# Four edits to a graph network layer stack on one core: two long softmax scans, a Newton step for the reciprocal, earlier search fetches, and a root product made before the aggregate is known

## The chip, the cores and the metric

The kernel runs on one core of one Trainium2 chip. The metric is the device time of one execution in microseconds; three executions of the kernel before took 6968.34 to 6971.14 us, with a median of 6968.39 us.

## The reference

Four graph layers run over the same 3125 nodes (16 features each) and 103125 edges sorted by destination; after each one `x = layernorm(x + layer(x))`. Cut to what matters:

```python
# L0, the softmax layer: per edge a 16 x 16 block of logits and of values
w_m = (efeat @ W_msg + b_msg).reshape(E, 16, 16)
w_a = (efeat @ W_attn + b_attn).reshape(E, 16, 16)
e1, e2 = w_m * feat[src][:, :, None], w_a * feat[src][:, :, None]
ex = exp(e2 - segment_max(e2, dst)[dst])
attn = ex / segment_sum(ex, dst)[dst]
ft = segment_sum(e1 * attn, dst).sum(axis=1)
# L1, four rounds on weights w from a small network on the edge features
msg = einsum('ei,eio->eo', nodes[src], w)
agg = segment_sum(msg, dst) * inv_deg
nodes = gelu(agg + nodes @ root_W[i] + root_b[i])
# L2: two rounds of h = relu(((1 + eps) * x + segment_sum(x[src], dst)) @ wa + ba) @ wb + bb, then log_softmax
# L3: messages as in L1 from another small network, mean over edges, bias, relu, batch norm
```

## The kernel before

Edges are padded to 204 chunks of 512 (`CH`), or 816 tiles of 128. There are eight stages: the softmax layer L0, then seven "phases" p = 1 to 7 (four rounds of L1, two of L2, one of L3). Each engine has its own program, and semaphores set the order.

**L0.** A chunk is laid out as 128 partitions x (two halves of 512 edges), so 256 (input, output) pairs over 512 edges. Per chunk, GpSimd gathers the node rows with four indirect DMAs (`gather0`, L547), TensorE transposes them and forms the logits and values (`project`, L845 to L857), and VectorE (`front`, L1075 to L1097) multiplies, runs a running maximum in two scans of 512 (L1084) and subtracts. ScalarE (`exps`, L705 to L712) makes `bb` = exp(new maximum's correction of the edge's own term) and `aa` = exp(decay). GpSimd multiplies `be = bb * e1` (`weigh`, L558). VectorE then (`sums`, L1121) runs the two sums, each half by itself: `out[t] = aa[t] * out[t-1] + bb[t]` for the denominator `ss` and the same over `be` for the numerator `qq`. That is four scans of 512, each of which starts from a column of the chunk before. TensorE (`rows`, L877) transposes the sums, ScalarE copies them (L720) and stores them in DRAM (`softmax_sums`). VectorE's queue order is `front(c)`, then `sums(c-1)`; GpSimd's is `gather0(c)`, `weigh(c-4)`, `split_ef(c-4)` in every fourth chunk, `side(c)` (one-off preparations in chunks 4 to 19), `find_near`.

Only the value at the last edge of each node is wanted. Which edge that is, is searched on the chip: for each of 25 (`HI`) blocks of 128 nodes, `find_near` (L640) fetches the tile of destinations in which the last edge lies, in five groups of five beside the last five chunks; VectorE compares and counts (L1182, L1183), after a few small steps knows `last_edge` (L1193) and signals GpSimd, which fetches the 25 x 128 rows of `softmax_sums` (L649), in five groups (`SPLIT`). For each group VectorE computes `1/den` (L1221), `num * (1/den)` (L1222) and a sum over the inputs (L1223); then comes the layer norm.

**Phases.** At the start of each phase the node table is stored in DRAM (SyncE, L474), and VectorE splits it into three bf16 parts `xs` (L1230, then `split`, L1174 to L1177), from which TensorE can pick rows with one-hot matmuls (`gather`, L917), while GpSimd fetches the other tiles by indirect DMA (L664). The four instructions of `split` read f32 and write through a view whose inner step is not one element: `part.rearrange("p (j f g) -> p j g f")`. TensorE waits for `xs_ready` before its first instruction of a phase. At the end of each phase the last running sums are fetched from DRAM (L672, 25 indirect DMAs); then VectorE adds them up (L1312), and in the rounds of L1:

```python
done(v.tensor_tensor(N1, AGG, over_f(inv_deg[:, :]), ALU.mult))    # L1315
dense()      # TensorE transposes the nodes, ScalarE copies them, TensorE multiplies by root_W
done(v.tensor_tensor(N1, N1, DENSE, ALU.add))                      # L1317
done(v.tensor_tensor(N1, N1, over_h(nb[:, B_ROOT + p - 1, :]), ALU.add))   # L1318
function()   # ScalarE: gelu (L739)
```

`done` waits on VectorE for the instruction it wraps. `pipeline(eng, stages, lead)` writes out `lead` chunks one by one and puts the others in a loop of four; a stage that does something in one particular chunk only can do it in the written-out ones.

## Time and profile before

| | |
|---|---|
| median of three executions | 6968.39 us |
| the profiled execution, its own time | 6972.81 us |
| its span, first to last instruction | 6971.0 us |
| VectorE busy | 6145.5 us, 88% |
| TensorE matmul busy | 5640.4 us, 81% |
| GpSimd busy | 4916.5 us, 71% |
| ScalarE busy | 3039.0 us, 44% |
| mean granted TensorE clock | 0.915 |
| L0, from the start to the store of the first table | 2385.8 us |
| phase 1; phases 2 to 4; phases 5 and 6; phase 7 | 924; 700, 700 and 705; 411 and 419; 727 us |

Busy shares are means over stages whose limits differ. A time in a row counts from the start of the span; "idle before, releaser" is how long the engine stood still ahead of the instruction, and what ended that. TensorE's ends are modelled, so its busy time is an upper estimate.

### The profile page before, as it was taken

The numbers are of one execution on the slowest core, as the hardware profiler recorded it, in microseconds if no ns is written. First come the engines' busy times: TensorE is split into PE (matmuls) and PEld (weight loads), VectorE is DVE, ScalarE is ACT, GpSimd is POOL, SyncE is SP. The second block draws the span as 40 slices with busy tenths as digits, with TensorE's granted clock in tenths as the row PEclk, the third lists the DMA queues.
The fourth block names the chain that finished last, engine by engine and source line by source line (L and its number), as shares of the span: only waits on it lengthen the run. The fifth ranks groups of instructions, "written<-read, shape, count | busy, mean of one in ns | idle before, by whom it ended". The sixth has DMA issues, their size and how long they took to land. (4 is left out here: it accounts for less than half of the span.)

```text
span 6971.0 us, 151546 instructions
## 1 busy us (share of the span) xinstructions
PE 5640.4 (81%) x42929; PEld 4058.9 (58%) x42929; DVE 6145.5 (88%) x7353; ACT 3039.0 (44%) x5027; POOL 4916.5 (71%) x4693
## 2 busy tenths in 40 slices
PE   5566776777766399997999799979997896968885
PEld 2333333333333266664788678867886896955553
DVE  7999999999999777775999799979997996969996
ACT  4566666666666133332444344434443000015553
POOL 8877777677776566665777677767776676767775
PEclk8888889888898699998999899989998998979998
DMA  4344444544445333432544355534553333422221
GB/s 128 124 151 156 155 153 154 158 151 155 157 151 154 101 99 99 100 99 72 115 118 116 83 112 117 116 85 111 117 117 86 70 77 53 77 46 52 53 53 35
DMA packets 828461, 754.18 MB, mean 108 GB/s; under 512 B 309932, under 2 KB 573443, under 8 KB 828128
## 3 DMA queue, kind: packets, MB, share of 16 engines
q1 hardware_dynamic: 451696, 349.41, 20.2%
q10 hardware_dynamic: 239904, 314.25, 12.8%
q0 software_dynamic: 136784, 89.56, 9.2%
q8 instruction: 40, 0.66, 0.0%
q14 instruction: 37, 0.30, 0.0%
HBM read 431.74 MB, written 320.93 MB: 108 GB/s over the span
## 5 line engine op out<-in xcount | busy, mean ns | idle before, releaser
L664 POOL DMA_INDIRECT xg<-node_table,idx x3196 | 3051.8, 955 | 1237.3 <-issue 894.7
L965 PE MATMUL psum<-kw_sb,arena 128*128 128x256 f32 x6528 | 1821.2, 381 | 0.0
L917 PE MATMUL psum<-arena 128*128 128x144 bf16 x22644 | 1546.6, 227 | 76.8 <-ACT arena L782 32.2
L917 PEld LDWEIGHTS psum<-arena 128*128 128x128 bf16 x22644 | 1460.5, 98 | 182.9 <-issue 123.9
L1286 DVE TENSOR_REDUCE arena<-arena 128x64 f32<-128x1024 f32 x1020 | 1233.4, 1209 | 206.3 <-PE psum L935 206.0
L1277 DVE TENSOR_TENSOR arena<-psum,xg 128x1024 f32<-128x1024 f32 x1020 | 1238.3, 1214 | 97.0 <-DMA xg<-node_table,idx 54.6
L965 PEld LDWEIGHTS psum<-kw_sb,arena 128*128 128x128 f32 x6528 | 1002.9, 191 | 387.8 <-issue 98.4
L547 POOL DMA_INDIRECT xg<-in_x_rep,idx x816 | 917.6, 1125 | 243.5 <-issue 201.4
L1121 DVE TENSOR_TENSOR_SCAN arena<-arena 128x512 f32<-128x512 f32 x816 | 1021.4, 1312 | 44.8 <-POOL arena L558 44.8
L852 PE MATMUL psum<-arena,wa_sb 128*128 128x512 f32 x816 | 586.9, 860 | 523.1 <-DVE arena L1097 507.9
L791 ACT COPY arena<-psum 128x128 f32<-128x128 f32 x714 | 187.9, 263 | 1705.9 <-PE psum L942 1650.6
L966 PE MATMUL psum<-bias_rows,ones_low 128*128 128x256 bf16 x3264 | 890.0, 273 | 0.0
L558 POOL TENSOR_TENSOR arena<-arena 128x1024 f32<-128x1024 f32 x204 | 549.2, 2692 | 349.7 <-ACT arena L712 349.3
L771 ACT ACTIVATE arena<-arena,con 128x384 bf16<-128x384 f16 x1224 | 662.3, 604 | 297.9 <-DMA arena<-src_key 297.4
L720 ACT COPY arena<-psum 128x512 f32<-128x512 f32 x816 | 440.7, 587 | 538.5 <-PE psum L877 538.2
L877 PE MATMUL psum<-con,arena 128*128 128x128 f32 x3264 | 466.5, 289 | 202.6 <-DVE arena L1121 156.2
L877 PEld LDWEIGHTS psum<-con,arena 128*128 128x128 f32 x3264 | 371.2, 145 | 402.0 <-issue 274.1
L852 PEld LDWEIGHTS psum<-arena,wa_sb 128*128 128x128 f32 x816 | 180.9, 244 | 720.6 <-DVE arena L1097 548.7
L1255 DVE TENSOR_TENSOR arena<-psum,arena 128x432 f32<-128x432 f32 (+1 forms) x918 | 496.7, 559 | 88.5 <-PE psum L917 79.8
L1084 DVE TENSOR_TENSOR_SCAN arena<-psum,arena 128x512 f32<-128x512 f32 x408 | 501.3, 1271 | 25.7
L782 ACT ACTIVATE arena<-arena,con 128x1152 bf16<-128x1152 bf16 x408 | 511.6, 1254 | 0.5
L1266 DVE TENSOR_REDUCE xg<-arena 128x48 f32<-128x432 f32 (+2 forms) x714 | 481.2, 674 | 12.6
(203 smaller groups left out, 6152.1 us busy)
## 6 DMA issues: line engine op xcount, KB each, us to landing
softmax_sums<-arena ACTq DMA_DIRECT2D x204, 1024.0 KB, 5.7
arena<-edge_hidden SPq DMA_DIRECT2D x612, 256.0 KB
arena<-start_mask SPq DMA_DIRECT2D x204, 256.0 KB, 4.1
edge_hidden<-arena ACTq DMA_DIRECT2D x204, 256.0 KB
xg<-node_table,idx POOLq DMA_INDIRECT x3196
running_sums<-arena ACTq DMA_DIRECT2D x714, 64.0 KB
arena<-src_key SPq DMA_DIRECT2D x408, 96.0 KB
arena<-ef_parts SPq DMA_DIRECT2D x1224, 21.0 KB
```

The source lines that it names most:

```text
L547: pool.indirect_dma_start(xg[:, b, k * P:(k + 1) * P], None, x_rep, bass.IndirectOffsetOnAxis(ap=idx[:, b, k:k + 1], axis=0)).then_inc(xg_ ...
L558: g.tensor_tensor(be[q], bb[q], e1[q], ALU.mult).then_inc(a_be, 1)
L664: pool.indirect_dma_start(xg3[:, b, k * F:(k + 1) * F], None, tables[p], bass.IndirectOffsetOnAxis(ap=idx3[:, b, k:k + 1], axis=0)).then_i ...
L771: last = s.activation(apart[:, j * m * P:(j + 1) * m * P], keys[b][:, 0:m * P], ACT.Abs, bias=minus_key[j])
L852: last = te.matmul(ps_wa[:, h * CH:(h + 1) * CH], wa_sb[:, h * HALF:(h + 1) * HALF], e16[q], start=True, stop=True)
L877: last = te.transpose(ps_rows[k % 2][:, n * W + h * HALF:n * W + (h + 1) * HALF], part[:, h * CH + k * P:h * CH + (k + 1) * P], ident)
L917: last = te.matmul(ps_g(p, b, k), hot[b][:, (j * m + k) * P:(j * m + k + 1) * P], xs[part][:, j * GF:(j + 1) * GF], start=(j == 0 and part ...
L965: te.matmul(o, hb[q][:, k * P:(k + 1) * P], kw3_sb[:, :], start=True, stop=False)
L966: last = te.matmul(o, ones_low[:, :], bias_rows[:, 0, 0:W], start=False, stop=True)
L1121: last = v.tensor_tensor_scan(dst_ap[q][:, at], aa[q][:, at], src_ap[:, at], before, ALU.mult, ALU.add)
L1277: v.tensor_tensor(prod[h].rearrange("p (k o i) -> p k o i", i=F, o=F), ps_w[h].rearrange("p (k o i) -> p k o i", i=F, o=F), x_rows.unsquee ...
L1286: v.tensor_reduce(msg[b][:, h * TPC * F:(h + 1) * TPC * F].rearrange("p (k o) -> p k o", o=F), prod[h].rearrange("p (k o i) -> p k o i", i ...
```

## The change

1. The sums of L0 get a layout of four strips of 513 columns (`sums_in`, `sums_out`; `aa` has two). Column 0 of each strip carries the value of the chunk before, and `aa` is zero there, so one scan of 1026 columns runs over both halves. ScalarE copies the last column of each strip to column 0 of the next chunk's input (`carry_sums`).
2. The reciprocal is replaced: ScalarE makes a first guess exp(-ln(den)), and VectorE does a Newton step, which yields `-1/den`; the sum is then subtracted from `x` instead of added to it.
3. The search fetches are issued one per chunk in chunks 20 to 44 instead of at the end; for this the two mask stores of SyncE move to chunk 8, and the written-out part grows (SyncE 8 to 16 chunks, GpSimd 20 to 48).
4. The node table is first copied into the transposed order in f32 (three copies of 144 columns), so that the four instructions of `split` read and write without gaps.
5. In the rounds of L1 the product `nodes @ root_W` and its bias are made before the last sums arrive.

```diff
@@ layout
-        ss, qq = [take(2 * CH) for _ in range(2)], [take(2 * CH) for _ in range(2)]
+        sums_out = [take(4 * (CH + 1)).rearrange("p (n c) -> p n c", n=4) for _ in range(2)]
-        aa, bb = [take(2 * CH) for _ in range(2)], [take(2 * CH) for _ in range(2)]
-        rel, be = [take(2 * CH) for _ in range(2)], [take(2 * CH) for _ in range(2)]
+        aa = [take(2 * (CH + 1)).rearrange("p (h c) -> p h c", h=2) for _ in range(2)]
+        sums_in = [take(4 * (CH + 1)).rearrange("p (n c) -> p n c", n=4) for _ in range(2)]
+        rel = [take(2 * CH) for _ in range(2)]
+        first_guess = [within(HI * SW + k * (HI // FIND * W), HI // FIND * W).rearrange("p (h c) -> p h c", c=W) for k in range(2)]
@@ SyncE
+                if c == 8:
+                    sp.wait_ge(marks_made, 2)
+                    sp.dma_start(keep_d.rearrange("(p t) -> p t", p=P), keep_h).then_inc(marks_stored, 16)
+                    sp.dma_start(key_d.rearrange("(p t) -> p t", p=P), key_h).then_inc(marks_stored, 16)
-            pipeline(sp, [(load_idx0, 0), (load_l0, 4), (load_others, 4), (turn_ef, 4)], lead=8)
-            sp.wait_ge(marks_made, 2)
-            sp.dma_start(keep_d.rearrange("(p t) -> p t", p=P), keep_h).then_inc(marks_stored, 16)
-            sp.dma_start(key_d.rearrange("(p t) -> p t", p=P), key_h).then_inc(marks_stored, 16)
+            pipeline(sp, [(load_idx0, 0), (load_l0, 4), (load_others, 4), (turn_ef, 4)], lead=16)
@@ GpSimd: weigh, find_near
-                g.tensor_tensor(be[q], bb[q], e1[q], ALU.mult).then_inc(a_be, 1)
+                g.tensor_tensor(sums_in[q][:, 2:4, 1:CH + 1], sums_in[q][:, 0:2, 1:CH + 1],
+                                e1[q].rearrange("p (h n) -> p h n", h=2), ALU.mult).then_inc(a_be, 1)
-                if not (isinstance(c, int) and c >= C - FIND):
+                if not (isinstance(c, int) and 20 <= c < 20 + HI):
-                if c == C - FIND:
+                if c == 20:
                     pool.wait_ge(marks_stored, 16 * 2)
                     pool.wait_ge(base_made, 1)
-                k = c - (C - FIND)
-                for h in range(k * HI // FIND, (k + 1) * HI // FIND):
-                    pool.indirect_dma_start(near[:, h, :], None, dst_tile,
-                                            bass.IndirectOffsetOnAxis(ap=tile_of[:, h:h + 1], axis=0)).then_inc(near_loaded[k], 16)
-
-            pipeline(pool, [(gather0, 0), (weigh, 4), (split_ef, 4), (side, 0), (find_near, 5)], lead=20)
+                h = c - 20
+                pool.indirect_dma_start(near[:, h, :], None, dst_tile,
+                                        bass.IndirectOffsetOnAxis(ap=tile_of[:, h:h + 1], axis=0)).then_inc(near_loaded[h * FIND // HI], 16)
+
+            pipeline(pool, [(gather0, 0), (weigh, 4), (split_ef, 4), (side, 0), (find_near, 0)], lead=48)
@@ ScalarE
-                s.activation(bb[q], rel[0], ACT.Exp, scale=-1.0)
+                s.activation(sums_in[q][:, 0:2, 1:CH + 1], rel[0].rearrange("p (h n) -> p h n", h=2), ACT.Exp, scale=-1.0)
                 act.wait_ge(a_rel, c * 2 + 2)
-                s.activation(aa[q], rel[1], ACT.Exp, scale=-1.0).then_inc(a_ab, 1)
+                s.activation(aa[q][:, :, 1:CH + 1], rel[1].rearrange("p (h n) -> p h n", h=2), ACT.Exp, scale=-1.0).then_inc(a_ab, 1)
+
+            def carry_sums(c, b, r):
+                q = b % 2
+                act.wait_ge(a_q, c + 1)
+                s.copy(sums_in[1 - q][:, :, 0:1], sums_out[q][:, :, CH:CH + 1]).then_inc(a_kept, 1)
-            pipeline(act, [(copy_x, 0), (carry, 1), (exps, 1), (copy_rows, 2)], lead=8)
+            pipeline(act, [(copy_x, 0), (carry, 1), (exps, 1), (carry_sums, 2), (copy_rows, 2)], lead=8)
+            for k in range(SPLIT):
+                act.wait_ge(sums_loaded[k], 16 * (HI // SPLIT))
+                if k >= 2:
+                    act.wait_ge(guess_used, k - 1)
+                s.activation(first_guess[k % 2], sq[:, k * HI // SPLIT:(k + 1) * HI // SPLIT, 0:W], ACT.Ln).then_inc(logs_made, 1)
+                act.wait_ge(logs_made, k + 1)
+                s.activation(first_guess[k % 2], first_guess[k % 2], ACT.Exp, scale=-1.0).then_inc(guess_made, 1)
@@ TensorE: end of a phase
+                if p < L2:
+                    dense(W_ROOT + p - 1)
                 pe.wait_ge(lmv_ready, p)
                 te.matmul(ps_agg[:, 0:NF], l_lo[:, :], lmv, start=True, stop=True).then_inc(agg_ready, 1)
-                if p < L2:
-                    dense(W_ROOT + p - 1)
@@ VectorE: sums
                 if started(c, 1):
-                    dve.wait_ge(a_q, c)
+                    dve.wait_ge(a_kept, c)
-                for dst_ap, src_ap in ((ss, bb[q]), (qq, be[q])):
-                    for h in range(2):
-                        at = slice(h * CH, (h + 1) * CH)
-                        before = dst_ap[1 - q][:, (h + 1) * CH - 1:(h + 1) * CH] if started(c, 1) else 0.0
-                        last = v.tensor_tensor_scan(dst_ap[q][:, at], aa[q][:, at], src_ap[:, at], before, ALU.mult, ALU.add)
-                    if dst_ap is ss:
-                        dve.wait_ge(a_be, c + 1)
+                decay = aa[q].rearrange("p h c -> p (h c)")
+                for n in range(2):
+                    if n == 1:
+                        dve.wait_ge(a_be, c + 1)
+                    last = v.tensor_tensor_scan(sums_out[q][:, 2 * n:2 * n + 2, :].rearrange("p h c -> p (h c)"), decay,
+                                                sums_in[q][:, 2 * n:2 * n + 2, :].rearrange("p h c -> p (h c)"), 0.0, ALU.mult, ALU.add)
@@ VectorE: end of L0
-                den, num = sq[:, at, 0:W], sq[:, at, W:2 * W]
-                done(v.reciprocal(den, den))
+                den, num, guess = sq[:, at, 0:W], sq[:, at, W:2 * W], first_guess[k % 2]
+                done(v.tensor_tensor(den, den, guess, ALU.mult))
+                done(v.scalar_tensor_tensor(den, den, 2.0, guess, ALU.subtract, ALU.mult))
+                dve.sem_inc(guess_used, 1)
                 done(v.tensor_tensor(num, num, den, ALU.mult))
-            done(v.tensor_tensor(N1, N2, XN, ALU.add))
+            done(v.tensor_tensor(N1, XN, N2, ALU.subtract))
@@ VectorE: phases
-                done(v.tensor_copy(xs_r, nodes[:, :]))
-                parts = [part.rearrange("p (j f g) -> p j g f", f=F, g=GROUP) for part in xs]
-                split(parts, xs_r[:, 0:NG * GF].rearrange("p (j g f) -> p j g f", f=F, g=GROUP))
+                for j in range(NG):
+                    at = slice(j * GF, (j + 1) * GF)
+                    done(v.tensor_copy(xs_r[:, at].rearrange("p (f g) -> p g f", g=GROUP),
+                                       nodes[:, at].rearrange("p (g f) -> p g f", f=F)), j == NG - 1)
+                split(xs, xs_r[:, 0:NG * GF])
+                if p < L2:
+                    dense()
+                    done(v.tensor_tensor(N2, DENSE, over_h(nb[:, B_ROOT + p - 1, :]), ALU.add))
                 dve.wait_ge(last_loaded, 16 * p)
...
                     done(v.tensor_tensor(N1, AGG, over_f(inv_deg[:, :]), ALU.mult))
-                    dense()
-                    done(v.tensor_tensor(N1, N1, DENSE, ALU.add))
-                    done(v.tensor_tensor(N1, N1, over_h(nb[:, B_ROOT + p - 1, :]), ALU.add))
+                    done(v.tensor_tensor(N1, N1, N2, ALU.add))
```

## Rows read from the trace of the kernel before

**Rows 1.** Busy time by stretch: window, length, PE, PEld, DVE, ACT, POOL busy (instructions), clock, DMA, GB/s.

```profile
500.00:1000.00 500.00, 356.76 (x1317) 192.97 (x1315) 494.19 (x423) 315.44 (x470) 353.58 (x284) 0.87 0.49 155
```

**Rows 2.** VectorE in order of time, one chunk: start, duration in us, instruction.

```profile
2131.01 1.21 DVE L1075 TENSOR_TENSOR psum<-psum,arena 128x1024 f32<-128x1024 f32 x1
...
2136.97 4.80 DVE L1121 TENSOR_TENSOR_SCAN arena<-arena 128x512 f32<-128x512 f32 x4
```

**Rows 3.** VectorE's last early wait in time order; waits, 130 to 2290 us (total, times, longest).

```profile
282.35 2.46 DVE L1121 TENSOR_TENSOR_SCAN arena<-arena 128x512 f32<-128x512 f32 x2 [5.83 <-POOL arena L558]
POOL arena L558 <- ACT arena L712: 348.5, 183, 7.9
```

**Rows 4.** Order of time, the end of L0.

```profile
2265.04 6.87 DVE L1121 TENSOR_TENSOR_SCAN arena<-arena 128x512 f32<-128x512 f32 x4
...
2277.78 7.54 DVE L1121 TENSOR_TENSOR_SCAN arena<-arena 128x512 f32<-128x512 f32 x6
...
2291.09 2.46 DVE L1121 TENSOR_TENSOR_SCAN arena<-arena 128x512 f32<-128x512 f32 x2 [5.76 <-POOL arena L558]
...
2298.07 0.39 ACTq L722 DMA_DIRECT2D softmax_sums<-arena  x1
...
2308.36 0.82 DVE L1182 TENSOR_TENSOR arena<-arena,con 128x640 f32<-128x640 int32 x1 [3.31 <-DMA arena<-in_dst_tile,tile_of]
...
2312.61 0.18 DVE L1193 TENSOR_SCALAR last_edge<-deg 128x25 int32<-128x25 f32 x1
...
2324.42 8.15 DVE L1221 RECIPROCAL arena<-arena 128x1280 f32<-128x1280 f32 x1 [7.08 <-DMA arena<-softmax_sums,last_edge]
...
2380.59 0.57 DVE L1224 TENSOR_TENSOR t<-t,xn 128x400 f32<-128x400 f32 x1
```

**Rows 5.** The same on GpSimd: first and last of the 25 fetches of sums.

```profile
2315.52 0.95 POOL L649 DMA_INDIRECT arena<-softmax_sums,last_edge  x1 [9.24 <-issue]
...
2347.72 0.95 POOL L649 DMA_INDIRECT arena<-softmax_sums,last_edge  x1 [0.30 <-issue]
```

**Rows 6.** Order of time, the end of phase 1.

```profile
3302.98 0.57 DVE L1312 TENSOR_TENSOR arena<-arena,psum 128x400 f32<-128x400 f32 x1 [31.79 <-DMA arena<-running_sums,last_row]
...
3309.45 0.54 ACT L739 ACTIVATE nodes<-t 128x400 f32<-128x400 f32 x1 [3.44 <-DVEq L1148]
```

**Rows 7.** Order of time, starts of phases 1, 2 and 5.

```profile
2393.81 0.58 PE L948 MATMUL psum<-arena,w_sb 63*128 63x512 bf16 x1 [82.17 <-DVEq L1233]
...
3318.92 3.40 PE L917 MATMUL psum<-arena 128*128 128x144 bf16 x27 [10.77 <-ACT arena L782]
...
5422.06 2.94 DVE L1243 TENSOR_SCALAR arena<-arena,con 128x640 bf16<-128x640 f16 x9 [0.23 <-DVE arena L1177]
```

**Rows 8.** One line's durations (min/median/max ns): chunk 0, steady chunks, 128-column scans.

```profile
L1121 DVE TENSOR_TENSOR_SCAN arena<-arena x4: 1191/1192/1598, 41.9 to 45.6; 128x512 f32<-128x512 f32 x4
L1121 DVE TENSOR_TENSOR_SCAN arena<-arena x472: 1253/1258/1279, 1005.7 to 2257.9; 128x512 f32<-128x512 f32 x158
L1297 DVE TENSOR_TENSOR_SCAN arena<-arena,psum x714: 407/470/481, 2436.2 to 6912.6; 128x128 f32<-128x128 f32 x164, 128x128 f32<-128x128 uint8 x15
```

**Rows 9.** Order of time around one chunk: the last step of front, and weigh.

```profile
1004.60 1.21 DVE L1097 TENSOR_TENSOR arena<-arena,psum 128x1024 f32<-128x1024 f32 x1
...
1009.96 2.72 POOL L558 TENSOR_TENSOR arena<-arena 128x1024 f32<-128x1024 f32 x1 [2.20 <-ACT arena L712]
```

**Rows 10.** DMA issues by line (page, part 6): KB each, median us to landing.

```profile
softmax_sums<-arena ACTq DMA_DIRECT2D x204, 1024.0 KB, 5.7
```

**Rows 11.** ScalarE in order of time, a change of function (Exp, then Ln) in phase 6.

```profile
6236.56 0.54 ACT L739 ACTIVATE t<-t 128x400 f32<-128x400 f32 x1 [2.74 <-DVEq L1148]
6237.12 1.28 ACT L739 ACT_TABLE_LOAD   x1
...
6238.41 0.22 ACT L739 ACTIVATE st<-st 128x25 f32<-128x25 f32 x1
```

**Rows 12.** Durations of the first instruction of split (min/median/max ns), all seven phases.

```profile
L1174 DVE CAST arena<-arena x7: 2044/2048/2050, 2386.3 to 6245.0; 128x432 bf16<-128x432 f32 x7
```

More of the change, by code:

```diff
@@ L359, in gnn_resnorm @@
         a_be, a_q = sem("a_be_ready"), sem("a_q_ready")
+        a_kept = sem("a_sums_kept")
         a_t, a_rows = sem("a_transposed"), sem("a_rows_ready")
@@ L874, in rows @@
                         pe.wait_ge(a_rows, c * TPC + k - 1)
-                    for n, part in enumerate((ss[b % 2], qq[b % 2])):
-                        for h in range(2):
-                            last = te.transpose(ps_rows[k % 2][:, n * W + h * HALF:n * W + (h + 1) * HALF],
-                                                part[:, h * CH + k * P:h * CH + (k + 1) * P], ident)
+                    for n in range(4):
+                        last = te.transpose(ps_rows[k % 2][:, n * HALF:(n + 1) * HALF],
+                                            sums_out[b % 2][:, n, 1 + k * P:1 + (k + 1) * P], ident)
                     last.then_inc(a_t, 1)
@@ L1012, in _ @@
                     dense(W_2B)
-                else:
+                elif p == L3:
                     for k in range(2):
@@ L1103, in side @@
                 dve.wait_ge(found, 1)
+                for q in range(2):
+                    done(v.memset(aa[q][:, :, 0:1], 0.0), False)
+                done(v.memset(sums_in[0][:, :, 0:1], 0.0), False)
                 done(v.tensor_scalar(tiles_below[:, :], ps_find, float(P // 2 * BY_ACT), None, ALU.add))
```

12 lines of the change are left out of this document (6 added, 6 removed).

## The prediction

> **What bounds the kernel now.** I read the page first (VectorE 88% busy), then busy time by stretch, then the order of time at the seams between stages. In the steady part of L0 the reader is to see VectorE busy 494 of 500 us [rows 1], and in order of time one chunk close behind the other. Four sum scans last 4.80 us together, 1.26 each, so they start (4.80 - 1.26) / 3 = 1.18 us apart and take 4.72 of the queue; `front` takes 2136.97 - 2131.01 = 5.96; the period is 10.68, with no idle time noted [rows 2]. This does not hold at the start: until 282 us VectorE again and again waits for `weigh`, since GpSimd still has its one-off work; the last such wait is that of chunk 15 [rows 3]. So a faster scan pays in chunks 16 to 203, 188 of them, and in no earlier one. At the seams the limits are chains. The end of L0 runs over search, fetches and 25 blocks of reciprocals [rows 4, 5]; the end of a phase over the last fetch, then VectorE, TensorE and ScalarE in turn [rows 6]; the start of a phase over the table store and whatever is ready last [rows 7].
>
> **Edit 1, two scans instead of four.** From 128 to 512 columns a scan grows by 1258 - 470 = 788 ns, 2.05 per column [rows 8]; the short ones read PSUM and may carry some ns for that, so I take 2.08. A merged scan has 514 more columns than one of 512: 1.07 us. What is saved is the fixed part. Of the 1.18 us between two scans, 512 x 2.08 = 1.065 is columns and 0.115 is fixed. And in chunk 0, where the start value is the constant 0.0 and not a column of the chunk before, three of the four scans last 1192 ns, 66 less than later [rows 8]; the new scans always start from a constant. So one takes 1.18 - 0.066 + 1.07 = 2.19 us, two 4.38, and a chunk gets 0.34 shorter. If the constant gave nothing: 2 x 2.25 = 4.50, 0.22 shorter. I take 0.34, since chunk 0 shows the same line with a constant; 0.22 is the other end. For the scans of chunks 16 to 201 (the last two belong to the next part) 186 x 0.34 = **63 us** (41 at the other end). The 513-column strides I cost at nothing.
>
> Who is next? The period becomes 10.34. GpSimd stood 348.5 us idle before `weigh` over 183 chunks, 1.9 each [rows 3], and keeps 1.6. ScalarE is busy 315 of 500 us [rows 1], 6.7 per chunk, and gets one tiny copy. That copy is a new wait: `sums(c)` needs `carry_sums(c-1)`, which stands in ScalarE's queue behind `exps(c)`. `weigh` starts, right behind the last exp, 5.4 us after the last step of `front` began, 4.2 after its place in the queue was over [rows 9]; so `exps(c)` is done by then, whereas `sums(c)` comes 4.38 + 5.96 = 10.3 later. Six us of cover; behind the copy are queued `copy_rows` and the next `copy_x`, which wait for TensorE's transposes of the same scans anyway. `weigh` is ready at 4.2 + 2.7 = 6.9 and wanted at 10.3 + 2.2 = 12.5: 5.6 us of cover.
>
> **Edit 3, search fetches early.** Each is one more indirect DMA on GpSimd, (2347.72 - 2315.52) / 24 = 1.34 us at most [rows 5]. That leaves 0.2 us idle per chunk in chunks 20 to 44, when GpSimd has just come out of its backlog. I take 2 us of stall; the ends are 0, and 25 x 1.34 = 33 if it never catches up. SyncE's wait for the masks stands in chunk 8, behind work that GpSimd does in its chunk 6; what is queued behind it runs chunks ahead: nothing.
>
> What it frees is at the end [rows 4]. (a) The scans of chunk 201 took 6.87 instead of 4.80, as `weigh` was queued behind fetches and a mask store: 2.1 us. (b) The last scans began at 2291.09 and ended 2.4 later at 2293.5, 15.7 after `front(203)` was through (2277.78). New: `be(203)` is ready at 6.9, the scans before it at 4.38 + 2.19 = 6.6, the end at 6.9 + 2.2 = 9.1: 6.6 saved. (c) The compares wait for no fetch: four of five pairs at 2 x 0.86 = 6.9, then from the fifth pair to `last_edge` 2312.61 + 0.18 - 2308.36 = 4.4, together 11.3, where it took 19.3: 8.0 saved. The fetches then start 2315.5 - 2312.8 = 2.7 later, as before. Next in line is the store of the last sums: issued 4.6 + 0.4 after the scans, landing 5.7 later [rows 4, 10], at 10.7; just in time. Sum: 2.1 + 6.6 + 8.0 = **17 us**.
>
> **Edit 2, Newton** [rows 4, 5]. The first five fetches of sums have landed 2324.42 - 2315.52 = 8.9 us after the first was issued, and so about 3.8 after the fifth; the last is issued at 32.2 and lands at 36.0. The old end is 2380.59 - 2315.52 = 65.1: five groups of 56.17 / 5 = 11.23, of which 8.15 is the reciprocal and 3.08 two instructions on 1280 columns. The new work per group is four of those, 6.2 us, at the pace of the fetches (5 x 1.34 = 6.7). So the last group decides: landing 36.0, Ln, Exp, 6.2. Activations of 25 and 400 columns took 0.22 and 0.54 us [rows 11], 0.85 ns per column, so 1280 take 1.3. Whether Exp needs a table load after Ln is not shown; Ln after Exp did, 1.28 us [rows 11]. I count one load between the two (the next Ln's lies in the wait for data): 3.9. End: 46.1; saved **19 us**, or 20.3 without the load.
> In those rows Ln starts 1.31 us after Exp ended. The Trainium skill (ScalarE: Activation LUTs, "What ACT_TABLE_LOAD costs") adds a drain of about 1.38 us to the load, 2.66 for each switch of set; the trace shows no such drain here. The same page ("Table sets: the hidden batching unit") has one set with both ln and exp; were that one loaded, no switch would be left, and the end would be 1.3 us earlier.
>
> **Edit 5, root product early.** Old: from L1312 to the gelu 3309.45 - 3302.98 = 6.47 us [rows 6]. New: L1312, L1315 and one sum, at 0.57 and some 0.04 of wait each: 1.9. Saved 4.6, in four rounds **18 us**. The product (some 4 to 5 us) moves ahead of L1308, into the 31.79 us in which VectorE waited for the 25 fetches [rows 6]; without that cover it would cost all of it back.
>
> **Edit 4, split.** One strided cast of 432 columns takes 2.05 us [rows 12]; contiguous ones are likely near the 0.57 that 400 columns take elsewhere [rows 6]. With three such instructions (the fourth, on f32, is dearer too) and three small copies in place of one, I estimate that `xs_ready` comes 4.5 us earlier. But is it last? In phases 2 to 4 TensorE's first gather waited for ScalarE's one-hots [rows 7], and the node fetches wait for the table store: nothing; phase 7 gets its one-hots from ScalarE too. In phases 1, 5 and 6 the next instruction followed 0.2 us behind the split [rows 7]; what is next are the loads issued behind the table store. Half of 4.5 in each of three, less what GpSimd's pace takes back: **5 us**; ends 0 and 3 x 4.5 = 14.
>
> **Sum.** 63 + 17 + 19 + 18 + 5 - 2 = 120 us off the profiled execution: span 6971 to 6851, its own time 6973 to 6853. That time is 4.4 above the median of the runs shown, so the median goes from 6968.4 to **6848 us**. About 0.2%, 14 us, is what a measurement of this kernel can tell from no change.
>
> **Rivals.**
> - *Only the count of scans pays.* The constant gives nothing, 0.22 per chunk. For it: chunk 0's scans ran at a moment when the other engines were at other work. Against it: the three agree within 2 ns. 22 less saved: 6870.
> - *GpSimd does not catch up in chunks 20 to 44.* For it: 0.2 us of margin, and no slack at 282.35 [rows 3]. Against it: VectorE lets `weigh` be 5.6 us late. 33 - 2 = 31 more: 6879.
> - *The split is last in all seven phases*: 7 x 4.5 = 32 instead of 5: 6821. Against it: the row of phase 2 [rows 7].
> - *Tables set ScalarE's pace.* If both switches of a group cost twice the load, ScalarE needs 2 x (2.6 + 1.3) = 7.8 us per group against 6.7 of fetches: end at 8.9 + 5 x 7.8 + 6.2 = 54.1, 8 us worse: 6856. By the page's figure of 2.66 it would come out so; the trace agrees with 1.3.
> - *Slower: the carry over ScalarE closes a loop.* Place: VectorE's first scan waits for `carry_sums(c-1)` behind `exps(c)`. It costs nothing until ScalarE is 6 us late, and the 120 us are eaten when each of 186 chunks stalls 0.65. At a stall of 1 us: 7034 - 6848 = 186 worse, 7034. Against it: ScalarE has 3.5 us free per chunk [rows 1].
>
> **Chances.** Mine, with its own spread of 6838 to 6860, 0.55; tables 0.07; 0.22 per chunk 0.15; GpSimd behind 0.1; split everywhere 0.05; smaller mishaps, 6880 to 6950, 0.04; the carry 0.03; nothing to see 0.01. Range for 8 in 10: 6832 to 6884. Faster by over 0.2%: 0.95; within 0.2%: 0.02; slower: 0.03.
>
> **What would show it.** Steady period 10.34 us; two scans of 1026 at 2.26 us each and no wait for ScalarE before them; no more than 2 us of waits for `weigh` between 300 and 560 us; 23 us from the end of `front(203)` to the first fetch of sums (37.7 before); 46 from there to the sum with `x`; gelu 1.9 after L1312 starts; in phase 5 the one-hots 2 us sooner after the table store. It is wrong if VectorE waits in the steady part, or if a scan of 1026 does not cost twice the columns and one fixed part.

## The result, and the profile after

The changed kernel takes 6910.2 us (median of 4 runs, 6903.3 to 6912.3), the kernel before 6969.6 (4 runs): ratio 0.991, 95% interval 0.9898 to 0.9922, some 60 us faster. Forecast were 120 us and a range up to 6884, so half of the gain is missing and the time lies outside the range. The profiled execution took 6903.3 us, the fastest of its four; its span of 6901.5 is 69.5 below that of before, and it is these 69.5 that the rows account for.

**The steady chunk.** VectorE in order of time (start, duration, instruction), answering to [rows 2]:

```profile
998.99 4.48 DVE L1140 TENSOR_TENSOR_SCAN arena<-arena 128x1026 f32<-128x1026 f32 x2
1003.38 1.21 DVE L1091 TENSOR_TENSOR psum<-psum,arena 128x1024 f32<-128x1024 f32 x1
...
1009.35 4.48 DVE L1140 TENSOR_TENSOR_SCAN arena<-arena 128x1026 f32<-128x1026 f32 x2
```

The period is 1009.35 - 998.99 = 10.36 us, and no wait is noted. Over chunks 48 to 200 it is 10.347 (10.672 before; forecast 10.34). Two scans last 4.48, one 2.29, so they start 2.19 apart: the forecast's 2.19.

**The start.** The same view near 390 us, and GpSimd beside it; then GpSimd's instructions by line from 300 to 560 us (count, busy us, mean ns, idle time before them with its releaser), and two of these lines in the kernel before:

```profile
390.90 2.30 DVE L1140 TENSOR_TENSOR_SCAN arena<-arena 128x1026 f32<-128x1026 f32 x1 [3.00 <-POOL arena L562]
393.70 1.23 DVE L1091 TENSOR_TENSOR psum<-psum,arena 128x1024 f32<-128x1024 f32 x1 [0.51 <-PE psum L869]
395.07 2.46 DVE L1100 TENSOR_TENSOR_SCAN arena<-psum,arena 128x512 f32<-128x512 f32 x2
...
399.69 3.69 DVE L1140 TENSOR_TENSOR_SCAN arena<-arena 128x1026 f32<-128x1026 f32 x1
```

```profile
388.68 2.18 POOL L562 TENSOR_TENSOR arena<-arena 128x1024 f32<-128x1024 f32 x1
391.03 2.96 POOL L644 DMA_INDIRECT arena<-in_dst_tile,tile_of  x1 [0.16 <-issue]
394.29 0.95 POOL L551 DMA_INDIRECT xg<-in_x_rep,idx  x1 [0.30 <-issue]
395.55 0.95 POOL L551 DMA_INDIRECT xg<-in_x_rep,idx  x1 [0.30 <-issue]
...
399.03 2.18 POOL L562 TENSOR_TENSOR arena<-arena 128x1024 f32<-128x1024 f32 x1
```

```profile
L551 POOL DMA_INDIRECT xg<-in_x_rep,idx x88 | 101.4, 1152 | 26.8 <-issue 24.7 <-ACT arena L716 2.1
L644 POOL DMA_INDIRECT arena<-in_dst_tile,tile_of x22 | 53.4, 2425 | 4.1 <-issue 4.1
L562 POOL TENSOR_TENSOR arena<-arena 128x1024 f32<-128x1024 f32 x22 | 48.1, 2188 | 0.4
L572 POOL CAST arena<-arena 128x112 bf16<-128x112 f32 x5 | 11.5, 2298 | 0.0
L575 POOL TENSOR_TENSOR arena<-arena 128x112 f32<-128x112 f32 x5 | 10.7, 2138 | 1.0 <-POOL arena L572 0.4
```

```profile
L547 POOL DMA_INDIRECT xg<-in_x_rep,idx x99 | 112.0, 1131 | 28.0 <-issue 24.5 <-DVE arena L1090 2.1
L558 POOL TENSOR_TENSOR arena<-arena 128x1024 f32<-128x1024 f32 x24 | 65.7, 2738 | 43.6 <-ACT arena L712 43.6
```

The fetch of tile codes at 391.03 comes up while VectorE's scan runs (390.90 to 393.20), and ends only at 393.99; by itself a DMA issue takes 0.95 (the next row). The scan at 399.69 comes up while `weigh` (L562) runs, to 401.21, and lasts 3.69 in place of 2.29. The casts and small products of `split_ef` take 2.30 and 2.14 in place of 0.28 and 0.40. GpSimd has no idle time left before `weigh` (0.4 us; before it had 43.6 us over 24 chunks), VectorE waits for `weigh`, and 300 to 560 us hold 22 chunks where there were 24. Waits of VectorE from 130 to 2290 us (total, times, longest), where [rows 3] had the last one at 282 us:

```profile
DVE arena L1140 <- POOL arena L562: 82.8, 16, 14.9
```

Where chunks start, from the first instruction of `front` (its product in PSUM) in time order (us):

| start of chunk | before | after | after less before |
|---|---|---|---|
| 4 | 71.1 | 71.4 | +0.3 |
| 16 | 268.2 | 280.6 | +12.4 |
| 20 | 316.8 | 331.7 | +14.9 |
| 44 | 572.9 | 619.2 | +46.3 |
| 48 | 615.6 | 662.0 | +46.4 |
| 200 | 2237.8 | 2234.7 | -3.1 |

Chunks 20 to 44, where the fetches now are, take 11.98 us each (10.67 before, 10.4 forecast). The steady part then wins 49 us, and the layer is only 3 us ahead at chunk 200.

**The end of L0** in order of time, and the first fetch of sums on GpSimd ([rows 4, 5]):

```profile
2271.68 4.47 DVE L1140 TENSOR_TENSOR_SCAN arena<-arena 128x1026 f32<-128x1026 f32 x2
2276.47 5.98 DVE L1140 TENSOR_TENSOR_SCAN arena<-arena 128x1026 f32<-128x1026 f32 x2 [0.32 <-issue]
...
2293.45 0.18 DVE L1211 TENSOR_SCALAR last_edge<-deg 128x25 int32<-128x25 f32 x1
...
2335.69 1.49 DVE L1240 TENSOR_TENSOR arena<-arena 128x1280 f32<-128x1280 f32 x1 [1.07 <-ACT arena L742]
...
2341.91 0.57 DVE L1245 TENSOR_TENSOR t<-xn,t 128x400 f32<-128x400 f32 x1
```

```profile
2294.49 1.00 POOL L653 DMA_INDIRECT arena<-softmax_sums,last_edge  x1 [16.37 <-DVEq L1212]
...
2327.80 0.95 POOL L653 DMA_INDIRECT arena<-softmax_sums,last_edge  x1 [0.30 <-issue]
```

ScalarE in order of time, the first and the last of the five groups (answering to [rows 11]):

```profile
2304.58 1.28 ACT L742 ACT_TABLE_LOAD   x1
2305.88 1.27 ACT L742 ACTIVATE arena<-arena 128x1280 f32<-128x1280 f32 x1
2307.16 1.28 ACT L740 ACT_TABLE_LOAD   x1
...
2331.70 1.27 ACT L740 ACTIVATE arena<-arena 128x1280 f32<-128x1280 f32 x1 [2.10 <-DMA arena<-softmax_sums,last_edge]
2332.99 1.28 ACT L742 ACT_TABLE_LOAD   x1
2334.28 1.27 ACT L742 ACTIVATE arena<-arena 128x1280 f32<-128x1280 f32 x1
```

From the end of `front(203)` to the first fetch of sums: 2294.49 - 2271.68 = 22.8 (23 forecast). The total is right, but two of its parts are not: the last scans end 10.8 after `front(203)` and not 9.1, since the first of them comes up while `weigh` runs (2275.86 to 2278.13) and lasts 3.80 in place of 2.29; and the first fetch starts 0.9 after `last_edge` and not 2.7. From there to the sum with `x`: 47.4 (46 forecast, 65.1 before).

**The phases**: VectorE at the end of phase 1 ([rows 6]), its `split` behind that, its one-hots in phase 5 ([rows 7]); then ScalarE's gelu.

```profile
3261.59 0.57 DVE L1338 TENSOR_TENSOR arena<-arena,psum 128x400 f32<-128x400 f32 x1 [30.76 <-DMA arena<-running_sums,last_row]
...
3264.16 0.92 DVE L1253 COPY arena<-nodes 128x144 f32<-128x144 f32 x3 [0.78 <-ACT nodes L756]
3265.11 0.39 DVE L1192 CAST arena<-arena 128x432 bf16<-128x432 f32 x1
3265.53 0.61 DVE L1193 TENSOR_TENSOR arena<-arena 128x432 f32<-128x432 f32 x1
...
5353.97 0.92 DVE L1253 COPY arena<-nodes 128x144 f32<-128x144 f32 x3 [0.15 <-DVE xn L1187]
...
5359.78 2.86 DVE L1266 TENSOR_SCALAR arena<-arena,con 128x640 bf16<-128x640 f16 x9 [2.77 <-DMA arena<-src_key]
```

```profile
3263.47 0.54 ACT L756 ACTIVATE nodes<-t 128x400 f32<-128x400 f32 x1 [35.98 <-DVEq L1166]
```

The gelu starts 1.88 after L1338 (forecast 1.9). The three copies and four instructions of the split end 3.0 us after its start (2347.16 to 2350.2), where one copy and four instructions took 7.65. In phase 5 the one-hots start 5.8 us after the split does, 2.1 sooner than before (5422.06 - 5414.19 = 7.87; forecast 2), and they now wait 2.77 us for a DMA: the split is no longer the last thing there. Phases 1 to 7, by the start of each one's split, are 7.3, 4.9, 4.9, 4.5, 1.8, 2.4 and 5.0 us shorter: 30.8, where 23 were forecast.

The account, profiled execution against profiled execution: to the first fetch of sums -21.0 (forecast -63 - 17 + 2 = -78), Newton -17.7 (-19), phases -30.8 (-23); sum -69.5 (-120). The miss is 57 us before that fetch, 1.3 in Newton, and 7.8 the other way in the phases.

### The profile page after: what moved, and what is told of

Read it like the earlier page. It is cut to its first block and busy times, and to the rows that moved or that the text cites. A ratio compares the mean times of both kernels' runs of the same rounds, so it can differ in the third digit from the quotient of the medians.

```text
span 6901.5 us, 151226 instructions
## 1 busy us (share of the span) xinstructions
PE 5628.6 (82%) x42929; PEld 4060.3 (59%) x42929; DVE 6017.5 (87%) x6967; ACT 3105.7 (45%) x5251; POOL 5082.2 (74%) x4693
## 5 line engine op out<-in xcount | busy, mean ns | idle before, releaser
L551 POOL DMA_INDIRECT xg<-in_x_rep,idx x816 | 1122.4, 1376 | 252.8 <-issue 216.4
L1140 DVE TENSOR_TENSOR_SCAN arena<-arena 128x1026 f32<-128x1026 f32 x408 | 948.6, 2363 | 102.6 <-POOL arena L562 102.3
L869 PE MATMUL psum<-arena,wa_sb 128*128 128x512 f32 x816 | 572.0, 840 | 510.8 <-DVE arena L1113 446.0
L562 POOL TENSOR_TENSOR arena<-arena 128x1024 f32<-128x1024 f32 x204 | 451.4, 2213 | 157.9 <-ACT arena L716 156.2
```

The costliest lines, as they stand in the source:

```text
L551: pool.indirect_dma_start(xg[:, b, k * P:(k + 1) * P], None, x_rep, bass.IndirectOffsetOnAxis(ap=idx[:, b, k:k + 1], axis=0)).then_inc(xg_ ...
L869: last = te.matmul(ps_wa[:, h * CH:(h + 1) * CH], wa_sb[:, h * HALF:(h + 1) * HALF], e16[q], start=True, stop=True)
L1140: last = v.tensor_tensor_scan(sums_out[q][:, 2 * n:2 * n + 2, :].rearrange("p h c -> p (h c)"), decay, sums_in[q][:, 2 * n:2 * n + 2, :].r ...
```

## The experiments

The theory, **H**: a GpSimd instruction that comes up while VectorE runs a sum scan is held until that scan ends, and the other way round. One hold lasts up to one scan, so merging two scans doubles it (1.26 to 2.3 us). Where GpSimd sets the pace, the start and, with one fetch more per chunk, chunks 20 to 44, the chunk gets longer; where VectorE does, it gets shorter. The rivals: **F**, the early fetches (or the longer unrolled code) cost the start their time whatever the scans are; **C** or **W**, the carry on ScalarE or the new layout does it.

Eleven kernels ran, each timed over 4 runs beside 7 of the kernel before. All times are medians; the ratio goes by the runs of before on the same chip. On these chips the kernel before took 6973.4 to 6973.6 us, 4 more than the 6969.6 of the result, and the changed kernel was timed only beside the latter: a difference from its 6910.2 can hold up to 4 us that are not the edit's.

**1. The fetches late again**

```diff
-            def find_near: if 20 <= c < 20 + HI: one fetch per chunk     (and the masks' store in chunk 8)
+            def find_near: if c >= C - FIND: five fetches per chunk      (and the masks' store behind L0)
```

> All edits but the third: the 25 search fetches stand beside the last chunks again, as before the change. Theory H (a GpSimd instruction that comes up while VectorE runs a sum scan is held until that scan ends, and the merged scan doubles the hold): the first 16 chunks stay about 12 us slower than before the change, since they have no search fetch in either kernel; chunks 20 to 44 fall from 12.0 to 10.3 to 10.7 us each, 34 to 42 us gained; the end of L0 loses 15 to 17. About 6885 us. Theory F (the search fetches and the longer written-out programs load GpSimd, whatever the scans are): the first 16 chunks are back at their old time too, about 6872 us.

Measured: 6881.2 us (6880.1 to 6881.7), ratio 0.9867 (0.9851 to 0.9884). Chunk 16 starts at 280.5 us, as in the changed kernel; chunks 20 to 44 take 10.35 us. So the 12 us lost up to chunk 16 don't come from the fetches, and the 1.63 per chunk (11.98 - 10.35) lost after it don't occur without them. The early fetches as built are a loss of 29 us by the medians and of 23.2 by the two profiled executions, though they save what was forecast at the end: with them, `front(203)` is over 40.0 us later, and the sum with `x` only 20.8 later.

**2. The old scans, all else changed**

```diff
-                    last = v.tensor_tensor_scan(sums_out[...] 1026 columns, ... 0.0, ...)          (twice)
+                    last = v.tensor_tensor_scan(dst_ap[q][:, at] 512 columns, ... before, ...)      (four times)
```

> All edits but the first: four scans of 512 that start from the chunk before, no carry copy, search fetches early. Theory H: a hold is at most 1.26 us, so chunks 20 to 44 take 10.7 to 10.9 us each although the search fetch is there, the first 16 chunks are as before the change, and the rest is 10.68. About 6906 us, so the merged scans bring next to nothing as a whole. Theory F: chunks 20 to 44 still near 12, about 6945 us.

Measured: 6906.4 us (6903.6 to 6910.9), ratio 0.9904 (0.9887 to 0.992). Chunk 16 at 267.9 us, chunks 20 to 44 10.68 each, steady 10.675. GpSimd by line from 300 to 560 us, in this run:

```profile
L562 POOL TENSOR_TENSOR arena<-arena 128x1024 f32<-128x1024 f32 x24 | 60.3, 2513 | 6.5 <-ACT arena L715 6.2
L643 POOL DMA_INDIRECT arena<-in_dst_tile,tile_of x24 | 24.4, 1017 | 4.5 <-issue 4.2
```

The same fetches in the same chunks last 1.02 and not 2.43, and GpSimd still idles 6.5 us: with short scans the extra fetch fits. **F is refuted.** (The shorter hold is only a part of it: of these fetches one comes up under a sum scan, and lasts 1.62; in the changed kernel 17 of 22 do. With the shorter scans GpSimd meets them at other places.) Beside the rest of the change, the forecast's largest term brings nothing: 6906 without it, 6910 with it.

**3. Four scans of 513 columns in the new layout, constant start**

```diff
-                for n in range(2):
+                for n in range(4):
...
+                    last = v.tensor_tensor_scan(sums_out[q][:, n, :], aa[q][:, n % 2, :], sums_in[q][:, n, :], 0.0, ALU.mult, ALU.add)
```

> The changed kernel with the same layout, carry copy and constant start value, but each sum in two scans of 513 instead of one of 1026. Theory H: holds halve; first 16 chunks within 3 us of before the change, chunks 20 to 44 at 10.5 to 10.9 us, steady period 5.96 + 4 x 1.12 = 10.45 (0.11 more than merged). About 6885 us. Theory C (the carry copy over ScalarE, not the scans' length, slows the chunks in which GpSimd is late): 12.0 us stays in chunks 20 to 44, about 6927 us. Theory F: the same 12.0.

Measured: 6858.6 us (6856.2 to 6860.8), ratio 0.9836 (0.9819 to 0.9852). Chunk 16 at 264.5 us, chunks 20 to 44 10.46, steady 10.443. Layout, carry and fetches are as in the changed kernel, so **C and W are refuted**: only the scans' length differs. It did better than I expected by 26 us, and I have no account of these 26; in the traces the sum with `x` comes 42.0 us earlier than in the changed kernel. The constant start value brings 0.23 of the 0.33 us per chunk by itself.

**4. The old split**

```diff
-                for j in range(NG): done(v.tensor_copy(xs_r[:, at] as (g f), nodes[:, at] as (f g)))
-                split(xs, xs_r[:, 0:NG * GF])
+                done(v.tensor_copy(xs_r, nodes[:, :]))
+                split(parts, xs_r[...].rearrange("p (j g f) -> p j g f"))
```

> The changed kernel with the old strided table split. By the trace after the change, phase 1 began 2.7 us sooner, phases 5 and 6 took 2 us less each and phase 7 5 us less. If the split is the cause: 10 to 12 us slower than the changed kernel, about 6921 us, with phase 7 back at 726 us. If phase 7's gain is chance alignment of the queues: about 6916 us, and phase 7 stays near 721.

Measured: 6915.1 us (6909.4 to 6918.1), ratio 0.9916 (0.9899 to 0.9932); the intervals overlap. By phase: 1 917.0 (917.0 in the changed kernel), 2 to 4 within 0.2, 5 410.1 (409.1), 6 418.6 (417.0), 7 726.6 (721.4). The 5.2 of phase 7 look like the split's, but they are not, as phase 7 of all the runs shows. Busy time in its first 20 us; ahead of the last two numbers stands TensorE's granted clock. First the changed kernel, then run 5 below, which has the same split:

```profile
6180.10:6200.10 20.00, 10.97 (x94) 7.79 (x95) 8.32 (x14) 10.77 (x19) 10.54 (x12) 0.69 0.32 55
```

```profile
6122.40:6142.40 20.00, 12.01 (x74) 8.55 (x75) 5.34 (x10) 8.08 (x14) 10.47 (x11) 0.50 0.33 51
```

At 0.50, the lower of TensorE's two levels (1.2 GHz), for the whole 20 us, 74 matmuls got done instead of 94. In all the runs, from the phase's start to its aggregate it takes 704.4 to 705.0 us in the kernel before and in runs 4, 5, 7 and 9, and 698.7 to 699.4 in the changed kernel and runs 1, 2, 3, 10 and 11 (6, with the old split, 700.1; 8, 701.0). The granted clock over the first 20 us is 0.50 in each of the first group and 0.69 to 0.72 in each of the others. Runs 4 and 7 have the old split and 5 and 9 the new one: the time goes by the clock, not by the edit.

**5. Short scans in chunks 0 to 47, merged ones behind**

```diff
+                if isinstance(c, int) and c < 48:
+                    for n in range(4): ... 513 columns each, as in 3
+                    return
```

> The changed kernel, but chunks 0 to 47 run four scans of 513 columns with a constant start value, and chunks 48 to 203 the two merged ones. Theory H (a GpSimd instruction that comes up during a scan is held until the scan ends, so the length of one scan counts where GpSimd sets the pace, and the number of scans counts where VectorE does): chunk 16 starts near 264.5 us and chunks 20 to 44 take 10.46 us each, as with four scans everywhere (against 280.6 and 12.0 in the changed kernel), while chunks 48 to 200 take the merged 10.35 us each against 10.44. That is 0.096 x 155 = 15 us below the 6858.6 us of four scans everywhere: 6844 us, and below both kernels and all runs so far. Rival F (the fetches of tile codes cost 46 us in the start whatever the scans are): chunk 48 starts at 662 us and the time is 6905. Rival W (it is the merged layout with its write of the first column and ScalarE's carry that slows the start, not the scans' length): the same 6905, because the layout is kept.

Measured: 6850.3 us (6843.6 to 6851.7), ratio 0.9819 (0.9802 to 0.9835). Chunk 16 at 264.8, chunks 20 to 44 10.46, steady 10.345: each stretch as expected. **This is the version that beats both kernels**, by 60 us the changed one, and it lies within 3 us of the forecast for the change. (It is 8.3 us below 3, where 15 were expected. In the traces the sum with `x` comes 14.1 us earlier; phases 1 and 7, at a lower granted clock in their first 20 us, take 2.5 and 6.0 back.)

**6. The merged scans alone, on the kernel before**

```diff
+                for n in range(2): ... 1026 columns each, new layout, carry_sums on ScalarE; nothing else of the change
```

> The kernel before with the merged scans and their layout alone: the reciprocal, the late fetches of tile codes, the old split and the late dense products stay. Theory H: 12 us lost in chunks 2 to 16 (chunk 16 starts near 280.5 us against 268.2), then 0.33 us per chunk won over chunks 16 to 203 (62 us), so the first sums are there near 2316 + 0 - 50 + late fetches as before, and the time is 50 us, with the 8 us of waiting that return at the end of the layer 42 us, below the kernel before: 6929 us. The prediction's reading (the merge pays 63 us and costs nothing anywhere): 6908.

Measured: 6927.7 us (6924.9 to 6933.0), ratio 0.9931 (0.9915 to 0.9948). Chunk 16 at 281.9, then 10.34 per chunk. Edit 1 alone brings 46 us and not 63: 14.7 of the difference are there by chunk 20.

**7. Four scans of 513 with a constant start, alone, on the kernel before**

```diff
+                for n in range(4): ... 513 columns each, new layout, carry_sums on ScalarE; nothing else of the change
```

> The kernel before with the new layout and the carry on ScalarE, but four scans of 513 columns with a constant start value in place of four of 512 that start from a column: nothing else of the change. From the run with four scans: each chunk 0.23 us shorter from chunk 16 on (10.44 against 10.67), and chunk 16 itself 3.7 us earlier, since a scan without a column to start from is 66 ns shorter and none is longer. Theory H: 46 us below the kernel before, 6925 us, and so not slower than the merged scans alone, which have the faster chunk but the slower start. The reading that the merge is what pays: 0.07 x 4 x 186 is no more than the start values' part, 6950 us or above.

Measured: 6928.3 us (6926.9 to 6930.7), ratio 0.9934 (0.9918 to 0.9951). Chunk 16 at 264.9, 10.44 per chunk. The same time as 6: what merging adds in steady chunks, it takes back in the first 16.

**8. One input in place of two, in chunks 8 to 47**

```diff
+                if isinstance(c, int) and 8 <= c < 48:
+                    for n in range(2): ... the same waits
+                        last = v.tensor_reduce(sums_out[q][:, 2 * n:2 * n + 2, CH - 1:CH + 1],
+                                               sums_in[q][:, 2 * n:2 * n + 2, :].unsqueeze(2).broadcast_to([P, 2, 2, CH + 1]), X, ALU.add)
```

> The changed kernel, but in chunks 8 to 47 each merged scan (two inputs of 1026 elements) is replaced by one reduction that reads 2052 elements through one input, about as long (2.1 to 2.3 us) and with the same waits in front of it and the same signals behind it. The running sums of these chunks are left out, so the output is not the layer's. Theory H in its strict form (GpSimd is held only by a VectorE instruction that reads two operands of SBUF): GpSimd's instructions run through it, the weighing no longer holds it either, and chunks 20 to 44 take 10.4 us each and at most 10.7, against 12.0; chunk 48 starts some 40 us earlier, near 620 us, and the time is near 6865 us. Rival L (any long VectorE instruction holds GpSimd, or a semaphore that comes late because the instruction is long): 12.0 us per chunk stays, 6905 us. Rival F (the fetches themselves): 12.0 us stays as well.

Measured: 6840.4 us (6837.5 to 6845.4), ratio 0.981 (0.9793 to 0.9826). Chunk 16 starts at 260.4 us, 20 earlier than in the changed kernel; chunks 20 to 44 take 10.37 us, chunk 48 starts at 597.2 (662.0). The period is the expected one, and the time lies 25 us below the expected 6865: I had not counted what the start gains. VectorE and GpSimd in order of time in one chunk, then GpSimd by line from 300 to 560 us:

```profile
551.28 4.48 DVE L1141 TENSOR_REDUCE arena<-arena 128x4 f32<-128x2052 f32 x2
```

```profile
551.91 0.95 POOL L551 DMA_INDIRECT xg<-in_x_rep,idx  x1 [0.30 <-issue]
553.16 0.95 POOL L551 DMA_INDIRECT xg<-in_x_rep,idx  x1 [0.30 <-issue]
```

```profile
L551 POOL DMA_INDIRECT xg<-in_x_rep,idx x102 | 97.2, 953 | 30.8 <-issue 30.7
L562 POOL TENSOR_TENSOR arena<-arena 128x1024 f32<-128x1024 f32 x25 | 54.6, 2184 | 39.5 <-ACT arena L716 39.5
L644 POOL DMA_INDIRECT arena<-in_dst_tile,tile_of x23 | 22.8, 992 | 4.1 <-issue 1.5 <-PE psum L862 0.5
...
L575 POOL TENSOR_TENSOR arena<-arena 128x112 f32<-128x112 f32 x6 | 2.4, 397 | 1.2 <-POOL arena L572 0.4
L572 POOL CAST arena<-arena 128x112 bf16<-128x112 f32 x6 | 1.7, 279 | 0.0
```

VectorE's instructions are as long as the merged scans (4.48 for two), have the same waits and signals, and GpSimd's run through them in their own 0.95. So it is not the length, the semaphores or the count of instructions. By itself this run leaves a rival: the reduction is another operation and writes 4 columns where a scan writes 1026. The changed kernel's own trace settles that. `front` has scans too, with one operand in PSUM, and products that write 1024 columns to SBUF with one operand in PSUM. Of the 22 fetches of tile codes between 300 and 560 us, the 17 that come up under a sum scan last 2.79 to 2.97 us, and the 5 that come up under a scan of `front` last 1.00; the node fetches that come up under `front`'s scans and products (70 of 87) last 0.94 to 0.96, as the one at 395.55 does. What is left is the second operand in SBUF: the strict form of H. The Trainium skill (SBUF — State Buffer, "Who interferes with whom" and "Summary: rules for kernel authors") states such a rule: a VectorE instruction with two SBUF inputs contends with a GpSimd instruction that reads SBUF, and the second to come up waits for the first to end. The traces agree, with the fetch at 391.03 and the 992 against 2425 ns; that the issue of an indirect DMA is held like the casts and products is what these traces add.

The other way round only `weigh` is seen to hold a scan: between 300 and 560 us the 17 sum scans that come up while it runs last 2.99 to 3.94 us, and the 17 that come up while GpSimd issues an indirect DMA last 2.26 to 2.29, no longer than those that meet nothing (2.30).

**9. The inverse of 5: merged up to chunk 47, four scans behind**

```diff
+                if not (isinstance(c, int) and c < 48):
+                    for n in range(4): ... 513 columns each, as in 3
+                    return
```

> The changed kernel, but with the merged scans in chunks 0 to 47 and four scans of 513 columns in chunks 48 to 203: the other half of the mixture that was run before. Theory H: the start is the changed kernel's (chunk 16 near 280.6 us, 12.0 us per chunk in chunks 20 to 44, chunk 48 near 662 us) and chunks 48 to 200 take 10.44 us each, 0.096 x 155 = 15 us more than the changed kernel: 6925 us. A rival by which the merged scans cost the start nothing by themselves gives a start like that of four scans, chunk 48 near 605 us, and 6869.

Measured: 6922.9 us (6921.2 to 6923.2), ratio 0.9927 (0.9911 to 0.9944). Chunk 16 at 280.6, 11.99 per chunk in 20 to 44, chunk 48 at 663.3, then 10.44. As expected: the first 48 chunks alone decide between 6859 (run 3) and 6923.

**10. The reciprocal again, all else changed**

```diff
-                done(v.tensor_tensor(den, den, guess, ALU.mult))
-                done(v.scalar_tensor_tensor(den, den, 2.0, guess, ALU.subtract, ALU.mult))
+                done(v.reciprocal(den, den))
```

> The changed kernel with the reciprocal on VectorE in place of ScalarE's Ln and Exp and the Newton step. If the trace's 17.7 us from the first fetch of sums to the sum with x are all the Newton step's: 6928 us, 65.1 us for that stretch. If a part of them is not, since the fetches of sums also come after a shorter wait now, and runs with a reciprocal behind other starts showed 55 to 60 us for the stretch: 6918 to 6923.

Measured: 6923.1 us (6915.4 to 6926.4), ratio 0.993 (0.9913 to 0.9946), 13 us above the changed kernel. The time alone fits the second reading (6918 to 6923), but the trace decides for the first: the stretch takes 2359.49 - 2294.54 = 64.95 us, so the whole 17.5 (64.95 - 47.4) is the Newton step's. None of the runs shows a stretch of 55 to 60 us with a reciprocal: before and runs 6 and 7 have 65.1. The spans differ by 11.8 only, since the phases took 5.8 us less in this execution, at a granted clock of 0.76 in place of 0.61 in the first 20 us of phase 1.

**11. The nodes' product late again, all else changed**

```diff
-                if p < L2: dense(W_ROOT + p - 1)                  (ahead of the wait for lmv, and on VectorE ahead of L1308)
+                if p < L2: dense(W_ROOT + p - 1)                  (behind the aggregate, as before)
```

> The changed kernel with the nodes' product behind the aggregate, as before. By the rows, phase 1 is 7.3 us longer (924.3 against 917.0 in the runs with and without this edit) and phases 2 to 4 are 4.5 to 4.9 us longer each: 21 us, 6931 us. The prediction's own reading is 4 x 4.6 = 18 us: 6928. Phase 7, which the edit does not touch, stays at 721 us.

Measured: 6923.4 us (6921.1 to 6928.3), ratio 0.9931 (0.9915 to 0.9948), 13 us above the changed kernel. Phase 1 takes 921.8 us (917.0), phases 2 to 4 701.0, 699.4 and 704.3 (694.9, 694.6, 700.2): 4.8 + 6.1 + 4.8 + 4.1 = 19.8 us, between the two readings (18 and 21); the spans differ by 17.7. The time is 5 us below the lower of the two expected ones.

## Why the prediction was wrong, point by point

**The step that failed** is in edit 3: "That leaves 0.2 us idle per chunk in chunks 20 to 44 ... I take 2 us of stall". GpSimd's load was taken from the trace of before and edit 1 was taken only to shorten the period around it. But GpSimd's instructions contain holds by VectorE's scans, and these grow with the length of one scan. The trace of before had the sign: its node fetches average 1131 ns between 300 and 560 us, where a fetch with no two-input instruction beside it takes 0.95 [rows 5]. Run 8 gives GpSimd's load without holds: 10.37 - 39.5 / 25 = 8.8 us per chunk, fetch included. The changed kernel's rows add per chunk 4 x (1152 - 953) = 0.80, 2425 - 992 = 1.43, and each fourth chunk (2298 - 279) + (2138 - 397) = 3.76, so 0.94: together 3.2, and 8.8 + 3.2 = 12.0, which is the period measured. These chunks took 46.3 - 14.9 = 31.4 us more than before, where 24 x 0.34 - 2 = 6 less was expected.

The rival "GpSimd does not catch up" had the place right, a tenth of the chance, and a price 31 above the forecast, where these chunks came out 38 above it. Its bound, 25 x 1.34 = 33, was no bound, since it priced a fetch that nothing holds. Adding the two edits' costs apart was the error: run 6 shows edit 1 alone at 10.34 in these chunks, run 2 shows edit 3 without it at 10.68, and only both give 11.98.

**The second failure** is the same one earlier: "a faster scan pays in chunks 16 to 203 ... and in no earlier one" is right in that it does not pay there, but it was costed at nothing and costs 12.4 us: GpSimd, with the masks and `split_ef` in its queue, sets the pace. Runs 1 and 6 show the 12 to 14 us without any early fetch, runs 3, 5 and 7 show them gone with shorter scans, and from chunk 4 to 16 GpSimd is busy 15.4 us per chunk in the changed kernel and 14.4 before. By the table, against 0.34 less per chunk from chunk 16 on, the miss is 12.4 up to chunk 16, 3.8 up to 20, 37.6 up to 44 (with the 2 us of stall that were granted), 1.4 up to 48 and 2.0 behind it: 57.2, which is the 57 but for rounding.

**Right:** edit 1 in the steady part (2.19 us between scans, 10.347 per chunk, so the constant's 66 ns were real: runs 3 and 7 have 0.23 us for it); the prediction's terms add up to 2.184 per scan rather than 2.19, which changes nothing; the carry over ScalarE cost nothing. The end of L0 (22.8 us against 23) is right in part by luck: the scans' end came 1.7 later, by the same hold, and the fetch 1.8 sooner after `last_edge`. Run 1 less the changed kernel shows 40.0 - 20.8 = 19 saved there. The gelu's 4.6: phases 2 to 4 are 4.9, 4.9 and 4.5 shorter.

**Newton**, the mechanism right, the size 1.3 us off: 47.4 against 46.1. The tail behind the last Ln was as forecast (2335.69 - 2331.70 = 3.99, then 6.2), but that Ln starts 37.2 after the first fetch and not 36.0: the 25 fetches took 33.3 us to issue, not 32.2, since some were held by Newton's two-input instructions: the nine that came up under one last 1.15 to 1.60 us, the three under the one-input sum 0.95, and in run 10, without Newton, all 25 take 32.1. The tables rival was wrong: the compiler loads a table at both switches, and they are 1.28 us and no more.

**Edit 5**: the term was 18 in four rounds; run 11 shows 19.8 in the trace, the mechanism as forecast.

**Edit 4**: `xs_ready` came 4.6 us earlier (7.65 - 3.05; forecast 4.5). Of it 1.0 and 1.6 us reached the end of phases 5 and 6 (run 4). In phase 1 the clock hides the answer: with the same split it lasts 916.7 to 917.5 us in the changed kernel and runs 1, 2, 5 and 9, and 914.5 to 915.0 in runs 3, 8 and 10. The first 20 us of it, in the changed kernel and in run 10:

```profile
2347.20:2367.20 20.00, 13.50 (x61) 7.58 (x62) 7.78 (x21) 5.17 (x8) 10.14 (x11) 0.61 0.34 58
```

```profile
2364.70:2384.70 20.00, 13.37 (x72) 8.27 (x73) 8.72 (x22) 5.97 (x9) 10.28 (x11) 0.76 0.37 75
```

Edits 4 and 5 as runs 4 and 11 have them come to 2.6 + 19.8 = 22.4 us, against 23 forecast for the phases, a little too much for one and too little for the other. So the 7.8 us by which the phases beat the forecast are not shown to be the edits': 5.0 are phase 7, at the higher clock, and phase 1's 7.3 hold 4.8 of edit 5 (run 11) and 2.5 that may be split or clock. Such swings are the likely reason why the changed kernel's profiled execution, at 6903.3, says 69.5 and its median 60; single executions of one kernel differ by up to 11 us here (run 10: 6915.4 at a mean granted clock of 0.920, the other three 6920.0 to 6926.4 at 0.916 to 0.918).

**Left open**: what decides when the clock rises in phases 1 and 7, and what the split is worth in phase 1.

## What to carry to other kernels

When an edit makes instructions of one engine longer and fewer, ask who else is held while one of them runs: two operands in SBUF on VectorE hold GpSimd's instructions for up to one instruction's length, and the hold costs where GpSimd sets the pace. Price two edits that lean on the same engine's slack together, and read that slack with the holds counted as load that the edit can change. Where the limits differ by stage, take the form of the loop body by stage too: short scans in the first 48 chunks and merged ones behind gave 6850 us, twice the gain of the change as it was made.

## What was not expected of the hardware

- An indirect DMA on GpSimd, though it computes nothing, is held as well: 2425 ns in place of 992, up to 2.97 us, until 0.8 us after the scan's end. Its issue does not hold a scan in turn (2.26 to 2.29 us).
- `weigh` got shorter: from 1000 to 2200 us its median is 2733 ns before and 2735 in run 2 (operands in rows of 512 columns), 2316 and 2317 in runs 3 and 7 (513 columns, four scans), 2217 in the changed kernel (513, two scans). A part of it is the hold: where it comes up outside the sum scans it takes 2.36 to 2.38 us in run 2 (12 times between 300 and 560 us) and 2.18 to 2.21 in run 3 (all 25 of that stretch). The 0.18 us between these go with the layout; by what mechanism, no run shows.
- A start value taken from a column, in place of a constant, costs a scan some 60 ns: 10.67 against 10.44 us per chunk with four scans each (runs 2 and 3, which differ in the layout too; [rows 8] have 66 ns in one layout).
- Ln and Exp in turn load a table each time, 1.28 us, and the next activation starts 1.30 us after the load did (2304.58, 2305.88): no further pause is seen in any of the five groups.
- The cast of 432 columns to bf16 takes 0.38 us from contiguous columns, where the strided one took 2.05 [rows 12].
